# The second expert layer six steps behind the first, and an order of its own for the last six steps

## What was changed

FFN2 of a group runs in step s = group + 6 in place of group + 4, and the steps run to 37. x2, the rows that wait for FFN2, gets four slots in place of two. The scores stay at s-2 and the values at s-3, but for the last group, whose scores are in step 34 and whose values are in step 35. Steps 32 to 37 have a body of their own on ScalarE, VectorE and TensorE: the values of a group are one step behind its scores again, and the projection and x2 one step behind the values. GpSimd forms the last two x1 + bo in steps 33 and 35.

```diff
-LOWEST_STEP, LAST_STEP = -1, GROUPS + 3
+LAG = 6
+X2_SLOTS = 4
+LOWEST_STEP, LAST_STEP = -1, GROUPS + LAG - 1
...
-        x2 = sb("x2", [PART, 2, 2, D])
+        x2 = sb("x2", [PART, X2_SLOTS, 2, D])
...
+        def score_of(s):
+            if s.const == GROUPS + 2:
+                return Step(GROUPS - 1)
+            return s - 2 if (s - 2).within(GROUPS - 1) else None
+
+        def value_of(s):
+            if s.const == GROUPS + 3:
+                return Step(GROUPS - 1)
+            return s - 3 if (s - 3).within(GROUPS - 1) else None
+
+        def values_by(s):
+
+            return max(0, min(s.const - 2, GROUPS - 1)) + (s.const >= GROUPS + 3)
+
+        def residual_of(s):
+
+            return value_of(s if s.const < PAIRS else s - 1) if s.const != PAIRS else None
+
         def gates_of(s):
...
-                if (s - 1).within(PAIRS + 1):
+                if (s - 1).within(PAIRS - 1):
                     x1_bo_step(s - 1)
...
+                if s.const in (PAIRS + 1, PAIRS + 3):
+                    x1_bo_step(Step(PAIRS - 1 + (s.const - PAIRS - 1) // 2))
...
+            def drain_body(s):
+                n = s - LAG
+                if (s - 1).within(PAIRS):
+                    qk_step(s - 1, 0)
+                second_step(s + 1, gates_of(s))
+                if (s - 1).within(PAIRS):
+                    qk_step(s - 1, 1)
+                    v_step(s - 1)
+                gateT_step(s + 1)
+                bias_step(FFN2, n)
+                scale_step(FFN2, n, 0)
+                if (n + 1).within(GROUPS):
+                    normalise_step(LN3, n + 1)
+                scale_step(FFN2, n, 1, range(0, 1))
+                if (n + 1).within(GROUPS):
+                    hi_step(TD, n + 1)
+                if value_of(s):
+                    hi_step(TO, value_of(s))
+                scale_step(FFN2, n, 1, range(1, 2))
+                if score_of(s):
+                    exp_step(score_of(s))
+                if s.const - 1 == PAIRS:
+                    for t in range(2):
+                        qk_step(s - 1, t)
+                    v_step(s - 1)
...
 
                 ops = attn_ops
+                await_(dve, ops, a.times(ATTN_OPS))
                 dve.wait_ge(qk_copied, a.times(2, 4))
...
                 dve.wait_ge(proj_done, a.times(1, 1))
                 dve.wait_ge(x1_bo_done, a.times(1, 2))
-                await_(dve, base_done[FFN2], (a - 1).times(1))
+                await_(dve, base_done[FFN2], (a - X2_SLOTS + 1).times(1))
                 for t0, t1, at in runs(slots_of(a, 1)):
-                    last = nc.vector.tensor_tensor(x2[:, a.slot, t0:t1].rearrange("p t n -> p (t n)"),
+                    last = nc.vector.tensor_tensor(x2[:, a.const % X2_SLOTS, t0:t1].rearrange("p t n -> p (t n)"),
                                                    proj_bank[:, t0 * D:t1 * D],
...
+            def drain_body(s):
+                n, scores, values = s - LAG, score_of(s), value_of(s)
+                for part in range(3):
+                    gate_step(s + 1, gates_of(s), part)
+                if values:
+                    weights_step(values, 1)
+                    value_step(values)
+                elif scores:
+                    score_step(scores)
+                if residual_of(s):
+                    x2_step(residual_of(s))
+                if (n + 1).within(GROUPS):
+                    stats_step(LN3, n + 1)
+                chain_step(FFN2, n, 0, 1)
+                if values:
+                    value_sum_step(values)
+                elif scores:
+                    score_sum_step(scores)
+                chain_step(FFN2, n, 0, 3)
+                if values and scores:
+                    score_step(scores)
+                    score_sum_step(scores)
+                chain_step(FFN2, n, 1, 1)
+                if scores:
+                    weights_step(scores, 0)
+                if (n + 1).within(GROUPS):
+                    lo_step(TD, n + 1)
+                if values:
+                    lo_step(TO, values)
+                chain_step(FFN2, n, 1, 3)
 
             run_steps(dve, body)
 
...
                     pe.wait_ge(attn_ops, n.times(ATTN_OPS, ATTN_OPS))
                     await_(pe, lo_done[TB], after_pair(s - 1))
+                    if s.const >= PAIRS:
+                        pe.wait_ge(gateT_copied, (s + 1).times(1, 1))
                 else:
                     pe.wait_ge(normed_done[{TA: LN1, TB: LN2, TD: LN3}[i]], n.times(2, 2))
                     if i == TA:
-                        await_(pe, lo_done[TD], (s - 4).times(1, 1))
+                        await_(pe, lo_done[TD], (s - LAG).times(1, 1))
+                        await_(pe, x2_done, values_by(s - 1))
                     elif i == TB:
                         pe.wait_ge(gateT_copied, (s + 1).times(1, 1))
                     else:
-                        pe.wait_ge(x2_done, (s - 3).times(1, 1))
+                        await_(pe, x2_done, values_by(s if s.const < PAIRS else s - 1))
...
-                filling = s.reg is None and s.const < 4
-                drains = s.reg is None and s.const >= PAIRS - 1
-                drained = s.reg is None and s.const >= PAIRS
+                filling = s.const < LAG
+                last_full = s.const == PAIRS - 1
+                if s.const >= PAIRS:
+                    drain_body(s)
+                    return
                 if s.within(PAIRS):
-                    ffn_step(FFN1, s, s, 0, range(2 if s.reg is None and s.const <= 4 else 0, 4))
+                    ffn_step(FFN1, s, s, 0, range(2 if s.const <= LAG else 0, 4))
                 if s.const >= 0 and (s + 1).within(PAIRS):
                     T_step(TA, s + 1, s)
-                if s.reg is None and 1 <= s.const <= 4:
+                if 1 <= s.const <= LAG:
                     T_step(TB, s - 1, s - 1)
                 if s.within(PAIRS):
                     ffn_step(FFN1, s, s, 1)
                 logits_step(s)
-                if drained:
-                    ffn_step(FFN2, s - 4, s, 0, range(0, 2))
-                if (s - 3).within(GROUPS):
-                    T_step(TO, s - 3, s)
+                if value_of(s):
+                    T_step(TO, value_of(s), s)
+                if (s - 1).within(PAIRS):
+                    qk_step(s - 1, s, 0)
+                    qk_step(s - 1, s, 1)
+                if (s - 1).within(PAIRS):
+                    v_step(s - 1)
+                if value_of(s):
+                    projection_step(value_of(s), s)
+                if filling:
+                    ffn_step(FFN1, s + 1, s + 1, 0, range(0, 2))
+                gateT_step(s)
+                if (s - LAG).within(GROUPS):
+                    ffn_step(FFN2, s - LAG, s, 0, range(0, 1))
+                    bias_step(FFN2, s)
+                if (s + 1).within(PAIRS):
+                    bias_step(FFN1, s)
+                if (s - LAG).within(GROUPS):
+                    ffn_step(FFN2, s - LAG, s, 0, range(1, 4))
+                    ffn_step(FFN2, s - LAG, s, 1, range(0, 1 if last_full else 4))
+                if (s - LAG + 1).within(GROUPS):
+                    T_step(TD, s - LAG + 1, s)
+                if (s - LAG).within(GROUPS) and last_full:
+                    ffn_step(FFN2, s - LAG, s, 1, range(1, 4))
+                if s.within(PAIRS) and not filling:
+                    T_step(TB, s, s)
+
+            def drain_body(s):
+                n = s - LAG
+                logits_step(s)
+                ffn_step(FFN2, n, s, 0, range(0, 1))
+                ffn_step(FFN2, n, s, 0, range(1, 2))
                 if (s - 1).within(PAIRS):
                     qk_step(s - 1, s, 0)
                     qk_step(s - 1, s, 1)
                     v_step(s - 1)
-                if drained:
-                    ffn_step(FFN2, s - 4, s, 0, range(2, 3))
-                if (s - 3).within(GROUPS):
-                    projection_step(s - 3, s)
-                if filling:
-                    ffn_step(FFN1, s + 1, s + 1, 0, range(0, 2))
+                ffn_step(FFN2, n, s, 0, range(2, 3))
+                if residual_of(s):
+                    projection_step(residual_of(s), s)
                 gateT_step(s)
-                if (s - 4).within(GROUPS):
-                    if not drained:
-                        ffn_step(FFN2, s - 4, s, 0, range(0, 1))
-                    bias_step(FFN2, s)
-                    if drained:
-                        ffn_step(FFN2, s - 4, s, 0, range(3, 4))
-                if (s + 1).within(PAIRS):
-                    bias_step(FFN1, s)
-                if (s - 4).within(GROUPS):
-                    if not drained:
-                        ffn_step(FFN2, s - 4, s, 0, range(1, 4))
-                    ffn_step(FFN2, s - 4, s, 1, range(0, 2 if drained else 1 if drains else 4))
-                if (s - 3).within(GROUPS):
-                    T_step(TD, s - 3, s)
-                if (s - 4).within(GROUPS) and drains:
```

(149 more changed lines are left out.)

36 lines of the change are left out of this document (15 added, 21 removed).

## The program it belongs to

```python
def ffn(x):      # 8 experts, the best 2 of each row
    gates = softmax(x_flat @ Wg + bg)
    topk_gates, topk_idx = top_k(gates, 2); topk_gates /= sum(topk_gates)
    expert_out = einsum('nd,edo->neo', x_flat, We) + be
    return sum(expert_out[topk_idx] * topk_gates)
def attn(x):     # 16 heads of 16
    xp = x @ Wp.T + bp
    q, k, v = (xp @ Wq.T + bq) * scale, xp @ Wk.T + bk, xp @ Wv.T + bv
    # row i attends to rows i-1, i, i+1 (modulo 2048)
    return softmax_attention(q, k[:, idx], v[:, idx]) @ Wo.T + bo
x = x + 0.5 * ffn(layernorm(x))
x = x + attn(layernorm(x))
x = x + 0.5 * ffn(layernorm(x))
```

## The kernel as it stood

| | before |
|---|---|
| median of 3 runs | 1096.53 us (1096.1 to 1097.75) |
| profiled execution | 1097.25 us, span 1095.2 us |
| granted clock, mean | 0.987 |
| TensorE (PE) busy | 1043.5 us, 95% |
| VectorE (DVE) busy | 878.9 us, 80% |
| GpSimd (POOL) busy | 714.5 us, 65% |
| ScalarE (ACT) busy | 530.0 us, 48% |
| chain that ended last | PE 87%, DVE 7%, issue 2% |

### Profiler output for the unedited kernel

The page is one execution under the profiler, slowest core; times in us unless marked ns, Lnnn a source line. Parts: engine busy times, 40 slices in busy tenths (PEclk is TensorE's granted clock), DMA queues, the critical chain, the costliest instruction groups (busy, mean ns, idle before and its releaser), DMA issues.

```text
span 1095.2 us, 17768 instructions
## 1 busy us (share of the span) xinstructions
PE 1043.5 (95%) x5459; PEld 881.7 (81%) x5459; DVE 878.9 (80%) x2441; ACT 530.0 (48%) x1181; POOL 714.5 (65%) x953
## 2 busy tenths in 40 slices
PE   4899899999999999999999999999999999999885
PEld 2677788888888888888888888888888888887663
DVE  3558888888888888888888888888888888888883
ACT  4254455554455555444555554455555444544331
POOL 2366677666677766666777666677766667655353
PEclk9799999999999999999999999999999999999998
DMA  6001000000000000000000000000000000000000
GB/s 168 10 25 39 16 20 20 1 20 20 20 20 21 20 10 10 20 20 20 21 20 19 2 20 21 20 20 20 21 13 8 20 20 20 11 11 1 20 10 19
DMA packets 12582, 23.04 MB, mean 21 GB/s; under 512 B 2212, under 2 KB 5812, under 8 KB 12488
## 3 DMA queue, kind: packets, MB, share of 16 engines
q1 hardware_dynamic: 9240, 13.37, 3.5%
q0 software_dynamic: 3248, 8.54, 2.7%
HBM read 12.47 MB, written 8.39 MB: 19 GB/s over the span
## 4 chain that ended last, share of the span: by engine, by line
PE 87%; DVE 7%; issue 2%; DMA 1%; ACT 1%; SPq 0%; POOL 0%; POOLq 0%; DVEq 0%; ACTq 0%
PE ffn_bank L893 20%; PE ffn_bank L895 20%; PE ffn_bank L894 20%; PE tr_bank L922 5%; PE tr_bank L934 4%; PE mix_bank L895 4%; PE mix_bank L894 4%; PE mix_bank L893 4%; PE mix_bank L959 2%; PE tr_bank L893 1%; DMA we_raw<-in_L_ffn_We 1%; PE tr_bank L894 1%; PE tr_bank L895 1%; DVE chain_sum L662 1%; DVE score L694 1%
## 5 line engine op out<-in xcount | busy, mean ns | idle before, releaser
L893 PE MATMUL ffn_bank<-we_hi,T_hi 128*128 128x512 f32 x1024 | 412.2, 403 | 3.5 <-DVE chain_sum L662 3.0
L895 PE MATMUL ffn_bank<-we_hi,T_lo 128*128 128x512 f32 x1024 | 402.7, 393 | 0.0
L894 PE MATMUL ffn_bank<-we_lo,T_hi 128*128 128x512 f32 x1024 | 401.5, 392 | 0.0
L454 ACT ACTIVATE we_raw<-ffn_bank,gate 128x256 f32<-128x256 f32 x512 | 206.9, 473 | 159.3 <-PE ffn_bank L895 158.8
L340 POOL TENSOR_TENSOR chain_sum<-chain_sum,we_raw 128x512 f32<-128x512 f32 x128 | 165.8, 1296 | 127.9 <-DVE chain_sum L662 127.5
L893 PEld LDWEIGHTS ffn_bank<-we_hi,T_hi 128*128 128x128 f32 x1024 | 194.1, 190 | 43.5 <-DVE chain_sum L662 4.5
L895 PEld LDWEIGHTS ffn_bank<-we_hi,T_lo 128*128 128x128 f32 x1024 | 193.5, 189 | 42.9
L894 PEld LDWEIGHTS ffn_bank<-we_lo,T_hi 128*128 128x128 f32 x1024 | 194.2, 190 | 35.3
L662 DVE SCALAR_TENSOR_TENSOR chain_sum<-ffn_bank,gate,chain_sum 128x256 f32<-128x256 f32 x256 | 111.2, 475 | 36.9 <-PE ffn_bank L895 36.9
L417 ACT CAST T_hi<-tr_bank 128x512 fp32r<-128x512 f32 x128 | 72.2, 590 | 132.8 <-PE tr_bank L922 109.7
L662 DVE SCALAR_TENSOR_TENSOR chain_sum<-ffn_bank,gate,base 128x256 f32<-128x256 f32 x128 | 61.4, 480 | 68.5 <-POOL chain_sum L340 29.5
(11 more groups left out here) (125 smaller groups left out, 1806.5 us busy)
## 6 DMA issues: line engine op xcount, KB each, us to landing
out_x<-y SPq DMA_DIRECT2D x31, 256.0 KB
we_raw<-in_L_ffn_We SPq DMA_DIRECT2D x2, 1024.0 KB, 14.0
x_in<-in_L_attn_x,x_row POOLq DMA_INDIRECT x60
x_in<-in_L_attn_x SPq DMA_DIRECT2D x2, 256.0 KB, 7.4
moved_qk<-qk SPq DMA_DIRECT2D x4, 124.0 KB
w_raw<-in_L_attn_Wq SPq DMA_DIRECT2D x1, 256.0 KB, 2.9
w_raw<-in_L_attn_Wk SPq DMA_DIRECT2D x1, 256.0 KB, 3.1
w_raw<-in_L_attn_Wv SPq DMA_DIRECT2D x1, 256.0 KB, 4.6
```

The source lines that it names most:

```text
L454: last = nc.scalar.activation(scaled[:, f, t, half, j], ffn_bank[b][:, j * D:(j + 1) * D], ACT.Copy, scale=gate[:, 2 * f + t, e:e + 1])
L893: nc.tensor.matmul(dest, hi[:, t, k, :], w_hi_[:, k, c0:c1], start=(first and k == 0), stop=False, skip_group_check=not first)
L894: nc.tensor.matmul(dest, hi[:, t, k, :], w_lo_[:, k, c0:c1], start=False, stop=False, skip_group_check=not first)
L895: last = nc.tensor.matmul(dest, lo[:, t, k, :], w_hi_[:, k, c0:c1], start=False, stop=(k == KB - 1), skip_group_check=not first)
```

## Measured

Change in run time: +0.64%.

| | before | after |
|---|---|---|
| median, 6 runs each | 1096.32 us (1095.33 to 1097.75) | 1103.27 us (1102.56 to 1104.95) |
| ratio, 95% interval | 1 | 1.0064 (1.0051 to 1.0077) |
| span of the profiled execution | 1095.2 us | 1100.6 us |

The change makes the kernel slower by 0.64%, some 7 us. The page after, its first part: busy us and share of the span, instructions. TensorE does the same work in the same busy time (1043.5 us before), and VectorE takes 4.5 us more, with the gate chains of two more steps.

The account below looks back on a forecast made before the run. The prediction took TensorE to bound the long middle and VectorE the drain's attention steps. Filling -22 us and drain +18 us made -4 us, or 1092.5 us, with a range of 1086 to 1099.

Parts of the forecast that it names:

- The middle does not change: Between filling and drain: TensorE bounds the steps at 31.1 us each, and the change leaves their order almost alone.
- The filling gets 22 us shorter: Steps 4 and 5 lose their second expert layer and get shorter by 10 to 12 us each, 22 in all.
- The price of a filling step: Steps 4 and 5 become like step 3, at about 19 to 21 us each.
- The wait for the first rows of the second layer: At layer two's first normalised rows: the wait stays, since it hangs on that step's gate chain.
- Two bare steps cost 29 us: In the drain: two second-layer steps are added; a bare one took 14.4 us, two make 29.
- Spread over more steps, the attention takes 11 of these 29 us back: In the drain: attention moves into bare steps where VectorE has room, so the drain grows by 18 us, not 29.
- +7 us for the lag: Filling and drain together, before spreading the attention: about 7 us more.
- The four intervals before: The old drain's four steps, the one up to 1014.23 taken as 22 us: 82 us in all.
- the double pass of scores and values of step 32: First drained step: it still has a score and a value pass, taken as 22 us.
- The third interval: In the drain: one of three steps with one attention pass each, estimated at 17, 16 and 16 us.
- The last two intervals: End of the drain: estimated at 15 and 14 us.
- The other side, 1100 us: Drained steps: gate chain and VectorE's new order keep TensorE waiting; four middle ones 18 us each, drain +25; slower, chance 0.20.

## Looking back

### Why the prediction was wrong

The forecast was 1092.5 us, 4 us faster, within 1086 to 1099; the kernel takes 1103.27 us, 0.64% slower. The main cause is the lag itself. A step of lag takes the second expert layer out of a full step of 31.6 us and leaves a filling step of 21.7, so it saves 9.9 us; it gives it back as a bare drained step of 14.4 us. That is a loss of 4.5 us for each, and runs of the old drain order with a lag of five, six and eight in place of four took 3.3, 9.5 and 17.1 us more than the kernel before. The filling step gives back so little because it is not TensorE's alone: TensorE is busy there for 19.94 and VectorE for 20.42 of 21.50 us. The order of its own that the last six steps got earned back about 3 of the 9.5 us.

- **The middle does not change: right.** Steps are 31.6 us before and after, with TensorE busy throughout.
- **The filling gets 22 us shorter: nearly right.** It gave 20.0 us. A mean of 31.1 us was read as the length of a full step, but it has the first step with a second layer (25.2 us), step 31 (30.4) and the first drained interval (23.8) in it; the steps in between are 31.6. The price of a filling step, 19 to 21 us, was low; it is 21.7. The wait for the first rows of the second layer stayed at 3.7 us, as forecast.
- **Two bare steps cost 29 us: right.** With the lag alone they were 14.4 us each, 28.8.
- **Spread over more steps, the attention takes 11 of these 29 us back, so that the drain grows by 18: this is the step that failed.** The drain grew by 26.0 us. The sum before it, +7 us for the lag, already pointed to a loss, and this term turned it into a gain. With the lag alone it grew by 29.2, so the new order took back 3 us and not 11. The term came from a division of VectorE's work over the six steps, at 22, 17, 16, 16, 15 and 14 us; they were 21.2, 22.1, 19.2, 15.2, 16.1 and 15.9, which is 9.7 us more. The four intervals before had been taken as 82 us and were 83.7, so that the growth was missed by 8.
- Where in it: the double pass of scores and values of step 32 was put into the first interval. But the first interval still has the end of the last full step, and TensorE is busy there for 21.1 of 21.1 us; the double pass comes after it, in the second interval of 22.1 us, with TensorE busy for 16.67 only. VectorE was not full either (18.95 us): for 2.51 us it waited for GpSimd's base of the expert sums, at the end of a chain that starts with VectorE's own value products and goes through ScalarE and TensorE. That is 5 us of the miss. How much of it is the double pass and how much the chain was not tried; putting the bias product back ahead of the fourth bank left the interval at 22.1. The third interval was TensorE's too (17.57 of 19.20 us), where VectorE's work was taken as the bound: 3 us more.
- The last two intervals were 3 us over the forecast: the last, priced as a bare one, has an output projection in it, and in each of the six steps TensorE waited 1.51 us for ScalarE, since the bias product stands behind the fourth bank there and ScalarE frees the first bank only after it has copied the bias rows. With the bias product put back ahead of the bank the kernel took 1101.63 us, so all six waits, 9.0 us together, were worth about 2 us; other waits of 4.6 us came in behind them.
- **The other side, 1100 us, by waits of TensorE in every drained step at 18 us for each of the four middle ones, with a chance of a fifth:** the nearer of the two. The four middle intervals were 22.1, 19.2, 15.2 and 16.1 us, 18.2 on average, and its drain, longer by 25 us (its own terms make 26), was met with 26.0. In part this is luck: no interval was 18 us, and the waits that are in every step were for ScalarE and worth about 2 us in all. What it missed besides is the 2 us of the filling and 0.9 us behind the last gates.

TensorE's idle time was not won back either. In the drain it is 12.9 us before and 12.0 after, in steps that are two more; what grew is its busy time, 70.8 to 97.6 us. With the lag alone, at a granted clock of 1.00 throughout the drain, it grew to 98.1 us, that is 13.6 us for each second layer that came in. In a filling step the same layer is worth 31.6 - 19.9 = 11.7 us of busy time. That is 1.9 of the 4.5 us between 9.9 and 14.4; the rest is what each side idles, 1.8 us in the filling step and 0.8 in the bare one. This splitting is read from the traces of one execution each; what makes a layer take more busy time when it stands alone was not tried. "Perfetto Trace Analysis" of the Trainium skill, section "Tensor Engine Instruction", says that the end of a TensorE record is modelled from its size; so the intervals between gates, which VectorE's records give, carry the account here and the busy times only illustrate it.

### What to carry to other kernels

Deepening a software pipeline moves work from the filling to the drain: price at both ends what a full step loses when the stage is taken out (here 9.9 us) against what the stage takes alone (14.4 us), and if the second is larger, every step of depth loses until a better drain earns it back. When work is divided over drained steps, find for each interval which engine is full, or whether a chain through several of them sets its length, and let the first one begin with what is left of the last full step. The sum of an engine's waits is no forecast of what taking them away gives, since others come in behind: of 9.0 us of waits 4.6 came back elsewhere, and the time won was about 2.

### What the runs showed of the hardware

TensorE's clock fell behind waits of a few us, and not behind every one of them. In step 32 of the changed kernel it waited 3.57 us; after that, matmuls of 512 columns first followed each other by 0.23 us, and then by 0.43 us. The timeline of TensorE (start, duration, engine, line), and the window of the slow stretch (its length, the busy us of PE, PEld, DVE, ACT and POOL, and the granted clock, 0.51 of full speed):

```profile
1006.76 0.39 PE L1018 MATMUL tr_bank<-wg,T_hi 128*128 128x16 f32 x2 [3.57 <-DVE T_lo L639]
...
1007.99 0.40 PE L979 MATMUL ffn_bank<-we_lo,T_hi 128*128 128x512 f32 x1
1008.22 0.56 PE L980 MATMUL ffn_bank<-we_hi,T_lo 128*128 128x512 f32 x1
1008.57 0.63 PE L978 MATMUL ffn_bank<-we_hi,T_hi 128*128 128x512 f32 x1
1009.00 0.63 PE L979 MATMUL ffn_bank<-we_lo,T_hi 128*128 128x512 f32 x1
```

```profile
1008.20:1011.60 3.40, 3.40 (x10) 2.61 (x9) 3.16 (x14) 0.20 (x1) 2.74 (x3) 0.51 0.00 0
```

That is the lower of the two levels, 1.2 GHz, and cost 1.7 us by an estimate, half of the 3.40. "TensorE: Matmul & The Clock Gate" of the Trainium skill, section "What's actually happening", names 1.2 and 2.4 GHz as the two levels; the trace agrees, with a granted clock of 0.51 in this window and 1.00 around it. With the long wait cut to 0.5 us, and waits of 1.65 and 0.35 us left before the gates and the bias product, the stretch was there again behind those, at 0.50. So shortening a wait did not save the clock.

The same code with the same wait can go either way. At the start of step 32 of the kernel before, TensorE waited 2.05 us and the clock stayed at 1.00. With the bias product put behind the fourth bank further on in that step it waited 2.02 us at the same place, and behind that the clock was 0.72 (the first window is of the kernel before, the second of this run):

```profile
1007.00:1013.00 6.00, 3.95 (x20) 3.00 (x19) 5.29 (x19) 1.28 (x3) 2.75 (x3) 1.00 0.00 0
```

```profile
1007.00:1013.00 6.00, 4.70 (x16) 3.85 (x17) 4.13 (x19) 1.28 (x3) 2.74 (x3) 0.72 0.12 44
```

The beginning of the kernel, which no variant changed in its first steps, differs from profile to profile in the same way. Granted clocks from 36 to 56 us, before and after:

```profile
36.00:56.00 20.00, 16.40 (x71) 12.76 (x71) 11.96 (x49) 6.39 (x16) 10.22 (x15) 0.91 0.05 14
```

```profile
36.00:56.00 20.00, 16.32 (x78) 12.79 (x77) 12.53 (x53) 7.08 (x18) 11.58 (x20) 1.00 0.05 14
```

The waits in it are the same within 0.1 us, the clock was 0.91 in one and 1.00 in the other, and the first step took 16.8 and 15.2 us. That is most of why the gates of step 3 came 1.4 us earlier after (110.7 us) than before (112.1). It is no effect of the change: with the changed kernel's low half put earlier in step 32 the first step took 16.8 us as well, and with nothing but the bias order of the drained steps changed in the kernel before it took 15.2. It may be a part of why these two spans differ by 5.4 us where the medians differ by 7.0; that was not tried.
